# One block of values moved behind the products ahead of it, and step products of a gated scan moved one step on

### Which function is being tuned?

```python
x = x + _L0_attn_a_ref(_layernorm(x), ...)   # 16 heads, |i-j| <= 16, only even differences
x = x + _L0_ffn_ref(...); x = x + _L0_attn_b_ref(...); x = x + _L0_ffn_ref(...)
x = x + _L1_attn_a_ref(...); x = x + _L1_ffn_ref(...)
x = x + _L1_attn_b_ref(...)                  # the gated scan
x = x + _L1_ffn_ref(...)

# first attention
q, k, v = split(x @ qkv_w.T + qkv_b); q, k = unit vectors by head
attn = softmax(where(allowed, q k^T, -inf)); out = (attn v) @ out_w.T + out_b

# gated scan, 16 states (DS) for each of 128 channels
xc = silu(conv(x) + conv_b);  dt = softplus(dt_raw);  A = -exp(A_log)
h  = exp(dt * A) * h + dt * B_t * x_t
y_t = sum(h * C_t, states);  s_t = mean(h * sigmoid(sg_t), channels)
out = concat(group_norm(y + xc * D) * silu(z), s) @ out_proj_w.T + res + u
```

### Which lines change?

In the first attention, the fifth window's values of the next chunk (`a0_v_pe(t, c + 1, 1)`) are issued behind the sums and products of the window before (`a0_values_pe(t, n - 1)`) and no longer ahead of them. In chunk 0 three matmuls whose result is never read (128x128 by 128x256) are put there.

In the gated scan, `m_steps_dve` of chunk 1 comes behind step 14 and no longer behind step 13; that of chunk 2 stands inside step 31, between its scan and the drive of step 32, and no longer behind step 30. On ScalarE the first decays of chunks 1 and 2 come behind the eviction of z, one step later. Line numbers of the diff are of the file, as in the profile.

```diff
@@ -417,10 +417,12 @@
                     if c > 0 and w == 4:
                         a0_project_pe(t, c - 1, (2, 3))
-                    if c + 1 < NCH and w == 4:
-                        a0_v_pe(t, c + 1, 1)
+                    if c == 0 and w == 4:
+                        unread_pe(t, 3, 6)
                 if n > 0:
                     a0_values_pe(t, n - 1)
+                if c + 1 < NCH and w == 4:
+                    a0_v_pe(t, c + 1, 1)
             a0_project_pe(t, NCH - 1, (0, 1, 2, 3))
@@ -1750,6 +1752,8 @@
             v.tensor_tensor_scan(h, h, DBX[:, u % 2, :], 0.0 if c % 2 == 0 else HL[:, n:n + 1], ALU.mult, ALU.add
                                  ).then_inc(m_st, 1)
             f1_dve(v, ups_from(u - 1), ticks_by(u - 1))
+            if u + 1 == 2 * DS:
+                m_steps_dve(v, 2)
             if u + 1 < NU and u + 1 != 3 * DS:
                 drive_dve(v, u + 1)
@@ -2075,9 +2079,9 @@
                 if u == 12:
                     m_x_silu_act(a, 1)
                     m_softplus_act(a, 1)
-                    decay_act(a, 16)
                 if u == 13:
                     m_evict_z_act(a, 1)
+                    decay_act(a, 16)
@@ -2101,9 +2105,9 @@
                 if u == 29:
                     m_x_silu_act(a, 2)
                     m_softplus_act(a, 2)
-                    decay_act(a, 32)
                 if u == 30:
                     m_evict_z_act(a, 2)
+                    decay_act(a, 32)
@@ -2177,7 +2181,7 @@
                 if u == 12:
                     m_bc_dve(v, 1)
-                if u == 13:
+                if u == 14:
                     m_steps_dve(v, 1)
@@ -2187,8 +2191,6 @@
                 if u == 29:
                     m_bc_dve(v, 2)
-                if u == 30:
-                    m_steps_dve(v, 2)
                 if u == 35:
                     stats_dve(v, 0)
```

### Where does the old version spend its time?

The page is one execution under the profiler, slowest core; times in us unless marked ns, Lnnn a source line. Parts: engine busy times, 40 slices in busy tenths (PEclk is TensorE's granted clock), DMA queues, the critical chain, the costliest instruction groups (busy, mean ns, idle before and its releaser), DMA issues.

```text
span 1110.4 us, 16059 instructions
## 1 busy us (share of the span) xinstructions
PE 1039.4 (94%) x6088; PEld 418.4 (38%) x6100; DVE 738.7 (67%) x1196; ACT 678.7 (61%) x1140; POOL 169.9 (15%) x119
## 2 busy tenths in 40 slices
PE   8899999989999999999999999999989979999998
PEld 5233333335433333333333334443334323334443
DVE  3688327346999999999999721226888898881110
ACT  4787525356188888888888773467566746624331
POOL 0222631006000000000000000000333332440000
PEclk9899999999999999999999999999999999999999
DMA  8000000038870320303000000000000000000000
GB/s 273 1 1 1 0 1 0 0 130 241 258 129 4 65 54 15 64 14 55 8 4 8 9 1 1 0 1 0 1 0 1 1 0 1 1 10 1 9 10 9
DMA packets 30243, 38.37 MB, mean 35 GB/s; under 512 B 7004, under 2 KB 21340, under 8 KB 29784
## 3 DMA queue, kind: packets, MB, share of 16 engines
q1 hardware_dynamic: 30168, 37.36, 13.2%
HBM read 23.23 MB, written 13.86 MB: 33 GB/s over the span
## 4 chain that ended last, share of the span: by engine, by line
PE 59%; DVE 13%; ACT 8%; issue 2%; another core or an unknown queue 1%; DVEq 0%; ACTq 0%
PE PS L1536 17%; PE PS L1059 9%; PE PS L1035 6%; DVE ffn L947 6%; ACT arena L1069 3%; PE PS L1521 2%; PE PS L937 2%; PE PS L1524 2%; PE PS L1547 2%; DVE PS L1084 2%; PE PS L1603 1%; PE PS L1101 1%; ACT arena L1075 1%; PE PS L1713 1%; PE PS L1002 1%
## 5 line engine op out<-in xcount | busy, mean ns | idle before, releaser
L1069 ACT ACTIVATE arena<-PS 128x384 f32<-128x384 f32 (+1 forms) x512 | 257.9, 546 | 81.4 <-PE PS L1035 68.8
L947 DVE CUSTOM_DVE_ANT_0 ffn<-PS,XP 128x1024 bf16<-128x1024 f32 x256 | 301.4, 1217 | 6.7 <-PE PS L937 5.0
L937 PE MATMUL PS<-arena 48*128 48x512 bf16 (+3 forms) x704 | 172.2, 323 | 5.6 <-DVE MX L947 5.5
L1035 PE MATMUL PS<-arena 50*128 50x512 bf16 (+3 forms) x640 | 169.1, 317 | 1.7 <-ACT arena L1069 1.7
L1059 PE MATMUL PS<-arena 128*32 128x256 f32 x2048 | 161.2, 390 | 1.4 <-ACT arena L1080 0.5
L1566 ACT ACTIVATE arena<-PS,w_scl 128x512 f32<-128x512 f32 x64 | 43.5, 687 | 136.5 <-PE PS L1536 136.3
L1536 PE MATMUL PS<-arena,w_h2T 128*128 128x512 f32 x256 | 116.0, 599 | 0.0
L1536 PE MATMUL PS<-arena,w_h1T 128*128 128x512 f32 x256 | 115.3, 594 | 0.4 <-DVE arena L1575 0.4
L1035 PEld LDWEIGHTS PS<-arena 50*128 50x128 bf16 x640 | 49.3, 93 | 101.2 <-ACT arena L1069 66.0
L1750 DVE TENSOR_TENSOR_SCAN arena<-arena 128x512 f32<-128x512 f32 x64 | 81.7, 1276 | 0.3
L1536 PEld LDWEIGHTS PS<-arena,w_h2T 128*128 128x128 f32 x256 | 48.8, 192 | 59.1 <-issue 56.6
(11 more groups left out here) (233 smaller groups left out, 1564.0 us busy)
## 6 DMA issues: line engine op xcount, KB each, us to landing
arena<-scr SPq DMA_DIRECT2D x64, 192.0 KB, 5.8
scr<-arena SPq DMA_DIRECT2D x16, 384.0 KB, 4.8
scr<-arena SPq DMA_DIRECT2D x16, 256.0 KB, 4.4
scr<-arena SPq DMA_DIRECT2D x16, 128.0 KB, 2.9
XP<-xT SPq DMA_DIRECT2D x1, 1024.0 KB, 4.9
w_h1T<-h1T SPq DMA_DIRECT2D x1, 1024.0 KB, 6.3
w_h2T<-h2T SPq DMA_DIRECT2D x1, 1024.0 KB, 8.0
out_xT<-XR SPq DMA_DIRECT2D x4, 256.0 KB, 2.2
```

The lines of the kernel that those rows point to most:

```text
L937: mm = t.matmul(PS[:, bank, k0 - lo:k1 - lo], packed(m, g, v, slice(q * P, (q + 1) * P), KP), packed(m, g, 2 + v, slice(k0, k1), KP), star ...
L947: v.tensor_tensor_reduce(JUNK[:, u % 2, :], PS[:, bank:bank + 2, :].rearrange("p a b -> p (a b)"), STRIP[:, at:at + S], 1.0, -3.0e38, ALU. ...
L1035: mm = t.matmul(PS[:, score_bank(T, i), at:at + b_ - a_], packed(n, g, 2 + v, slice(kt * P, (kt + 1) * P), KP + MROWS), packed(n, g, v, sl ...
L1069: nc.scalar.activation(PT[:, T % 2, score_head(T, i), a0_:a1_], PS[:, score_bank(T, i), a0_:a1_], ACT.Exp).then_inc(s_free, 1)
```

### How long did it take before?

| | |
|---|---|
| median of 3 runs | 1113.6 us (1113.49 to 1113.74) |
| profiled execution's time | 1112.25 us |
| its span | 1110.4 us |
| its mean granted clock | 0.994 |
| TensorE (matmul) busy | 1039.4 us, 94% |
| VectorE busy | 738.7 us, 67% |
| ScalarE busy | 678.7 us, 61% |
| GpSimd busy | 169.9 us, 15% |
| TensorE's share of the chain that ended last | 59% |
| eight matmuls of line 1536 in a row at 869.26 us | 3.60 us |

### What was expected?

TensorE was taken to set the time in all three places, waiting on order on another engine; -3.0 (attention) - 4.4 (chunk 1) - 0.2 (chunk 2) = -7.6 us, so 1113.6 becomes 1106.0 us, range 1103.5 to 1109.5.

### Faster or slower?

Faster: a run takes 0.54% less time than it did.

| | before | changed |
|---|---|---|
| median | 1113.55 us (4 runs, 1112.04 to 1113.74) | 1106.78 us (4 runs, 1106.08 to 1107.48) |
| ratio | | 0.9946, 95% interval 0.9933 to 0.9958 |
| profiled execution's time; its span | 1112.25 us; 1110.4 us | 1106.74 us; 1104.9 us |

What follows compares the result with a forecast made beforehand.

Steps and rivals of the forecast that it cites:

- the attention: First attention: 2 us of TensorE idle and about 1 us of slow matmuls come back, -3.0 us.
- chunk 1: Scan, chunk 1: step 14 runs in VectorE's wait for the logarithm, so TensorE gets its drive in time, -4.4 us.
- chunk 2: Scan, chunk 2: earlier drive of step 32 against later decays and more table loads, taken as -0.2 us.
- 3.4 for the wait: Scan, chunk 1: TensorE's 3.43 us idle before step 15's drive goes away, -3.4 us.
- 1.0 for the eight matmuls: Scan, chunk 1: TensorE's next eight matmuls, 4.65 us where the table has 3.60, speed up, -1.0 us.
- 2 us of wait: First attention: of TensorE's 2.24 us idle until VectorE evicts the first four windows' values, 2 us come back.
- 1 us of slow matmuls: First attention: sums taking 1.72 us where they take 0.96; about 1 us of slow matmuls comes back.
- the attention's later chunks: First attention, chunks 1 and 2: the same wait is short, so nothing is gained.
- The unread matmuls: First attention: three matmuls of about 0.4 us each fill TensorE's gap without costing.
- the drive of step 32 come 1.1 us earlier: Scan, chunk 2: one scan runs within VectorE's wait, bringing the drive TensorE idles 1.69 us for about 1.1 us forward.
- The late decays: Scan, chunk 2: first decay some 3 us later, scan of step 32 about 0.8 us later; TensorE's steps 33, 34 wait.
- The way to slower: Chunk 2: gelus held back, three PSUM banks fill, TensorE stalls over 3 us: 1116.5 us; chance of slower 0.02.

### Why was the prediction right or wrong?

The time came out inside the forecast's range: 1106.0 us forecast, 1103.5 to 1109.5, and 1106.78 measured. It came as near as that partly by luck. The forecast gain was 7.6 us and the measured one 6.8 by the medians, 6.0 by the ratio of 0.9946; the attention was put too high and chunk 1 too low. One step missed (chunk 2), and one gave a near number by a wrong split (attention).

**The main cause, chunk 1 of the scan (forecast -4.4 us, 4.9 measured).** The forecast said that VectorE stood still for a logarithm of ScalarE, with a scan step behind it that needed nothing from it, so that TensorE waited 3.43 us for the next drive and ran its next eight matmuls in 4.65 us and not 3.60. That is what the runs show. With the step products one step on, VectorE's wait fell from 2.76 to 0.32 us and TensorE's wait was gone. With the call that makes chunk 1's step products moved behind the next step on VectorE and nothing else, the kernel took 1107.97 us against 1112.86 (3.9 us less by the ratio of 0.9965, interval 0.9954 to 0.9975), and TensorE gained 4.92 us in eight steps; with the swap on ScalarE as well it gained 4.91. So it is VectorE's order alone. The three traces of the old order all had slow matmuls behind the wait, by different amounts: against them the gain is 4.9, 5.0 and 5.4 us. The forecast's terms, 3.4 for the wait and 1.0 for the eight matmuls, left out the short matmuls between them, which were slow too (0.58 us and not 0.38). The sum was 0.5 us small.

**Attention (forecast -3.0 us; 3.04 in the two traces, 1.8 on average).** The forecast split it into 2 us of wait and 1 us of slow matmuls. That split was wrong. In one execution of the old order the wait was there (2.25 us) and the clock did not drop, and the place took 40.72 us; with the new order it took 40.42 to 40.44 in every trace. So order alone is worth 0.3 us there, and 0.3 us more in the attention's later chunks, which the forecast put at nothing: two waits of 0.34 us each for the same eviction are gone. The products have to wait for VectorE in either order, since its normalization stands behind the eviction of the first four windows, and the fifth block then follows the products. The rest, up to 2.8 us, is the clock: in the other three executions of the old order its grant fell to 0.81 or 0.91 over 42 to 60 us, and they took 42.23 to 43.48 us. The forecast drew on the worst of these, so its 3.0 us met the 3.04 of the two traces by luck; the four together average 42.2 us, 1.8 above the new order. Over ten runs the attention's part of the change alone gave a ratio of 0.9984, 1.8 us, with an interval from 0.6 to 3.1.

The unread matmuls cost nothing at their own place, as forecast; what they guard against did not happen in the one execution of the new order without them, where TensorE idled 1.65 us and kept its clock. One trace does not show that it never would. And they may cost something elsewhere: in all three traces with them TensorE waits 0.45 to 0.64 us at 271 us for the landing of a DMA and loses 0.5 to 0.7 us, and in none of the five without them. What would tie the two together is not shown.

**Chunk 2 of the scan (forecast -0.2 us; +0.1 alone, +1.6 in the changed kernel's trace).** This is the step that failed. The forecast had the drive of step 32 come 1.1 us earlier, as one scan runs within VectorE's wait. It came no earlier: at the new place the first step product runs beside a sum of GpSimd, which the end of the scan sets off, and takes 1.63 us and not 0.69. With that sum held back until the step products are done it took 0.69 us, although ScalarE's table load still started with it, and TensorE's wait fell from 1.65 to 0.69. The Trainium skill says of this, on its page SBUF — State Buffer, under "Who interferes with whom", that a VectorE instruction with both inputs in SBUF and a GpSimd instruction that reads SBUF hold a shared port in turn, and the later one blocks. The trace agrees nearly: the product starts at 866.40, inside the sum of 866.21 to 867.48, and ends 0.55 us after it, where one that did all its work behind the sum would end 0.69 us after it. With the sum held back the drive, whose second input lies in PSUM, ran beside it (drive from 868.83, sum from 868.86) and took 0.69 us.

The late decays are the other half. The forecast did see them (first decay 3 us later, scan of step 32 0.8 us later, and so they came), but priced them against a gain that was not there. With GpSimd's sum held back the scan of step 32 waited 1.70 us for them, and the 0.99 us gained by step 32 were gone by step 36. Only with the decays put back ahead of the eviction as well did TensorE keep them. All but 0.1 of the 1.6 us that the changed kernel's trace lost at this place are a lower clock (0.88 over 866 to 880 us, 1.00 in the trace of before), in that execution; with chunk 2's move alone the same wait of 1.64 us passed without it.

**Sum.** The three parts alone (attention, chunk 1, chunk 2) gave ratios of 0.9984, 0.9963 and 0.9997; their product is 0.9944, the whole measured 0.9946. Within the intervals, each about 0.1% to either side, the gains add.

**The way to slower** that was named, a full ring of PSUM banks behind the late decays, did not occur: in the changed kernel's trace no FFN matmul waits for a bank between 866 and 880 us.

### What carries over to other kernels?

An engine that executes in order should not stand in a wait with work behind it that needs nothing from that wait; moving the waiting pair one step on gave 4.9 us in the trace and 3.9 us in the timed runs, for one line. Ask of the new place too who runs beside it: the same move in the next chunk gave nothing, because GpSimd's sum fell on it and because the producer's order had been changed with it. And a gap of TensorE read from one trace may be priced by the clock behind it, not by its length: look at the same gap in several executions before putting it into a sum.

### What did the runs show that was not expected?

- The same wait of TensorE (2.24 or 2.25 us) was followed by a granted clock of 0.81, 0.91 or 1.00 over 42 to 60 us in different executions, worth 0 to 2.8 us.
- The granted clock over 628 to 662 us, where all kernels have the same instructions and a wait of 1 us, was 0.90 or 0.95 in five of eight traces and 1.00 in three; the drop cost 1.4 to 1.6 us where it was 0.95 and 3.0 us where it was 0.90.
- A VectorE instruction of 0.69 us on two SBUF inputs took 1.63 us beside a GpSimd sum that had begun 0.18 or 0.19 us before it, in both traces where they met.
- Steps of the scan repeat to 0.02 us between traces of different kernels as long as the clock is full, so a place can be judged to 0.1 us where whole times spread over up to 5 us.
